# One stacked product in the embedding, and a reordered prologue in the slot experts of a two-layer language-model tower

### Which function is being tuned?

```python
# embedding: 179 columns from a table, 77 from the interpolated STFT magnitudes
word_embeds = emb_table[input_ids]
up = _linear_interp_last(feat, L)                  # 9 frames -> 512 tokens
stft_enc = up.T @ proj_w.T + proj_b
h = concatenate([word_embeds, stft_enc], axis=-1)  # 16 x 512 x 256
...
# last layer: top 2 of 16 experts, 64 slots per expert and batch
g = softmax(x @ w_router)
top_k_probs, positions, indices, expert_inputs = dispatch(x, g, cap=64)
o = (silu(expert_inputs @ w_gate) * (expert_inputs @ w_fc)) @ w_proj
h = h + collect(o, indices, positions, top_k_probs)
```

### Which lines change?

One product per token tile, and another order in the slot experts.

In the embedding the table and the projected frames are stacked in one tile of 74 rows, zero where they don't meet, and the one-hot and the interpolation weights in another, so that one product of 256 columns makes a token tile. GpSimd clears the stacked tile first. VectorE now copies the odd token tiles, ScalarE the even ones.

In the slot experts the identity comes from the stage before. SyncE loads the first eight slot tiles ahead of the router's weights and constants. VectorE and GpSimd normalise all four remaining batches before the first slot tile's multiplication, without waiting for the constants. TensorE and ScalarE take the first slot tiles ahead of the routed turning. GpSimd's power operations no longer stand between scatters and gathers. Pair 7 is routed 6 slot tiles earlier, and the additions of four pairs start earlier.

```diff
+            for k in range(2):
+                sp.dma_start(mix[V:ROWS_IN, k, :], A["interp"][:, :]).then_inc(interp_in, 16)
+            sp.wait_ge(table_set, 1)
+            sp.dma_start(table[0:V, :, 0:D_EMB], A["emb"][:, :].unsqueeze(1).to_broadcast([V, B, D_EMB])).then_inc(bias_in, 16)
+            sp.dma_start(table[V + FRAMES:ROWS_IN, :, D_EMB:D], A["proj_b"][:, :].unsqueeze(1).to_broadcast([1, B, D_STFT])).then_inc(bias_in, 16)
...
-            sp.dma_start(pfb[0:FRAMES, :, :], S["frames"].rearrange("(b t) j -> t b j", t=FRAMES)).then_inc(pf_back, 16)
+            sp.dma_start(table[V:V + FRAMES, :, D_EMB:D], S["frames"].rearrange("(b t) j -> t b j", t=FRAMES)).then_inc(pf_back, 16)
...
+            nc.gpsimd.memset(table[:, :, :], 0.0).then_inc(table_set, 1)
...
+            def take_tokens(j, k):
+                for q in range(1, TPB, 2):
+                    dve.wait_ge(tok_ready, j * 8 + k * 4 + q + 9)
+                    nc.vector.tensor_copy(H[:, bass.ds(j * 8 + k * 4 + q, 1), :].squeeze(1), tok[:, q, 0:D]).then_inc(tok_read, 1)
...
-                        pe.wait_ge(tok_copied, j * 8 + k * 4 + q + 1)
-                        nc.tensor.matmul(tok[:, q, 0:D_EMB], onehot[:, k, q * P:(q + 1) * P], emb[:, :],
-                                         start=True, stop=True)
-                        nc.tensor.matmul(tok[:, q, D_EMB:D], interp[:, q * P:(q + 1) * P],
-                                         pfb[:, bass.ds(j * 2 + k, 1), :].squeeze(1),
-                                         start=True, stop=True).then_inc(tok_ready, 1)
+                        pe.wait_ge(tok_read if q % 2 else tok_copied, j * 4 + k * 2 + q // 2 + 1)
+                        nc.tensor.matmul(tok[:, q, 0:D], mix[:, k, q * P:(q + 1) * P],
+                                         table[:, bass.ds(j * 2 + k, 1), :].squeeze(1), start=True, stop=True).then_inc(tok_ready, 1)
...
-    STEPS = (-5, 14)
-    ADD_FROM = (29, 54, 66, 78, 90, 102, 116)
+    STEPS = (-5, 8)
+    ADD_FROM = (28, 44, 62, 74, 87, 102, 116)
...
-            for dst, name in ((ident[:, :], "ident"), (wr[:, :, :], "w_router")):
-                sp.dma_start(dst, A[name]).then_inc(loaded, 16)
-            for dst, name in ((iota, "iota128"), (base, "batch_row"), (strict_f, "strict")):
-                sp.dma_start(dst[:, :], A[name]).then_inc(consts_in, 16)
...
             for n in range(XT):
                 load(n)
+            sp.dma_start(wr[:, :, :], A["w_router"]).then_inc(loaded, 16)
+            for dst, name in ((iota, "iota128"), (base, "batch_row"), (strict_f, "strict")):
+                sp.dma_start(dst[:, :], A[name]).then_inc(consts_in, 16)
...
-            norm.power(nc, pool, 0)
-            norm.power(nc, pool, 1)
+            for b in range(B - ROUTED):
+                norm.power(nc, pool, b)
             scatter(FIRST, 0, PT)
-            gather(0, 0, 2)
-            norm.power(nc, pool, 2)
-            gather(0, 2, 4)
-            norm.power(nc, pool, 3)
-            gather(0, 4, PT)
+            gather(0, 0, PT)
...
-            pe.wait_ge(loaded, 32)
-            turn_row(ROUTED, 0)
-            turn_row(ROUTED, 1)
             turn(0)
             turn(1)
             gate_up(0)
             turn(2)
             gate_up(1)
+            pe.wait_ge(loaded, 16)
+            turn_row(ROUTED, 0)
+            turn_row(ROUTED, 1)
...
+            for p in range(FIRST, PAIRS):
+                for k in range(5):
+                    ahead(p, k)
             dve.wait_ge(consts_in, 48)
...
-            for k in range(5):
-                ahead(FIRST, k)
             gated(0)
             gated(1)
             for n in range(N):
                 if n + 2 < N:
                     gated(n + 2)
-                for k in range(19):
+                for k in range(5, 19):
```

More of the change, by code:

```diff
@@ L72, in embed_tokens @@
         proj_w = m.sb("proj_w", [V, FREQS, D_STFT])
-        emb = m.sb("emb", [V, D_EMB])
+        ROWS_IN = V + FRAMES + 1
         pf = m.sb("pf", [HALF, 2, D_STFT])
-        pfb = m.sb("pfb", [FRAMES + 1, B, D_STFT])
-        interp = m.sb("interp", [FRAMES + 1, T])
+        table = m.sb("table", [ROWS_IN, B, D])
         ids_row = m.sb("ids_row", [V, 2, T], I32)
-        onehot = m.sb("onehot", [V, 2, T])
+        mix = m.sb("mix", [ROWS_IN, 2, T])
         spec = m.ps("spec", [V, 2, 512])
@@ L87, in embed_tokens @@
         onehot_ready, tok_ready, tok_copied = m.sem("onehot_ready"), m.sem("tok_ready"), m.sem("tok_copied")
+        table_set, tok_read = m.sem("table_set"), m.sem("tok_read")
         block = ctx.enter_context(nc.Block())
@@ L112, in _ @@
                                  ).then_inc(ids_in[k], 16)
+        @block.gpsimd
+        def _(pool):
+            nc.gpsimd.memset(table[:, :, :], 0.0).then_inc(table_set, 1)
         @block.vector
@@ L133, in _, with mark_tokens @@
             nc.vector.sem_inc(onehot_ready, 2)
-            with dve.Fori(0, PAIRS) as j:
+            def mark_tokens(j, k):
+                dve.wait_ge(ids_in[k], j * 16 + 16)
+                dve.wait_ge(tok_ready, j * 8 + k * 4 + 4)
+                nc.vector.tensor_scalar(mix[0:V, k, :], ids_row[:, k, :], part_id[:, 0:1], None, ALU.is_equal
+                                        ).then_inc(onehot_ready, 1)
+            def take_tokens(j, k):
+                for q in range(1, TPB, 2):
+                    dve.wait_ge(tok_ready, j * 8 + k * 4 + q + 9)
+                    nc.vector.tensor_copy(H[:, bass.ds(j * 8 + k * 4 + q, 1), :].squeeze(1), tok[:, q, 0:D]).then_inc(tok_read, 1)
+            mark_tokens(0, 0)
+            mark_tokens(0, 1)
+            with dve.Fori(0, PAIRS - 1) as j:
                 for k in range(2):
[L136 to L140, removed]
+                    take_tokens(j, k)
+                    mark_tokens(j + 1, k)
+            for k in range(2):
+                take_tokens(PAIRS - 1, k)
         @block.scalar
@@ L155, in _ @@
                 for k in range(2):
-                    for q in range(TPB):
+                    for q in range(0, TPB, 2):
                         act.wait_ge(tok_ready, j * 8 + k * 4 + q + 9)
@@ L174, in _ @@
             pe.wait_ge(mag_ready, 1)
-            pe.wait_ge(weights_in, 32)
+            pe.wait_ge(weights_in, 16)
             for h in range(2):
@@ L180, in _ @@
                 mm.then_inc(proj_ready, 1)
-            pe.wait_ge(bias_in, 16 * B)
-            pe.wait_ge(interp_in, 16)
+            pe.wait_ge(bias_in, 32)
+            pe.wait_ge(interp_in, 32)
             pe.wait_ge(pf_back, 16)
-            pe.sem_inc(tok_copied, 4)
+            pe.sem_inc(tok_copied, 2)
+            pe.sem_inc(tok_read, 2)
             with pe.Fori(0, PAIRS) as j:
@@ L1416, with masked_attention @@
 ROUTED = 12
-def masked_attention(nc, A, S, H, read_slot, weight):
+def masked_attention(nc, A, S, H, ident, read_slot, weight):
     GH = 4
@@ L1458, in masked_attention @@
         m = Bufs(nc, ctx, "ma")
-        wkv, wq, ident = m.sb("wkv", [P, 2, 2 * D]), m.sb("wq", [P, 2, D]), m.sb("ident", [P, P])
+        wkv, wq = m.sb("wkv", [P, 2, 2 * D]), m.sb("wq", [P, 2, D])
         strict, ones, iota = m.sb("strict", [P, P]), m.sb("ones", [P, P]), m.sb("iota", [P, KEEP])
@@ L2171, in _, with top2_experts @@
             copy_sums(GROUPS - 1)
-def top2_experts(nc, A, S, H, read_slot, weight, out):
+def top2_experts(nc, A, S, H, ident, read_slot, weight, out):
     N, PAIRS, PT, XT, GR = SLOT_ROWS // P, B // 2, 2 * TPB, 8, 8
     FIRST = ROUTED // 2
-    STEPS = (-5, 14)
-    ADD_FROM = (29, 54, 66, 78, 90, 102, 116)
+    STEPS = (-5, 8)
+    ADD_FROM = (28, 44, 62, 74, 87, 102, 116)
     with ExitStack() as ctx:
@@ L2182, in top2_experts @@
         wgu, wd = m.sb("wgu", [P, E2, 2, 2 * I2]), m.sb("wd", [P, E2, D])
-        ident, wr = m.sb("ident", [P, P]), m.sb("wr", [P, 2, E2])
+        wr = m.sb("wr", [P, 2, E2])
         iota, base = m.sb("iota", [P, P]), m.sb("base", [P, TILES])
@@ L2410, in _ @@
                 act.dma_start(wd[:, es, :], A["ex_down"][:, es, :]).then_inc(w_in[c], 16)
-            copy_row(ROUTED, 0)
-            copy_row(ROUTED, 1)
             copy_x(0)
@@ L2417, in _ @@
             silu(1)
+            copy_row(ROUTED, 0)
+            copy_row(ROUTED, 1)
             for n in range(N):
@@ L2602, in build @@
         with nc.sbuf_tensor("read_slot", [P, 2, TILES], I32) as read_slot, nc.sbuf_tensor("weight", [P, 2, TILES], F32) as weight:
-            masked_attention(nc, A, S, H, read_slot, weight)
-            top2_experts(nc, A, S, H, read_slot, weight, out)
+            with nc.sbuf_tensor("l1_ident", [P, P], F32) as ident:
+                masked_attention(nc, A, S, H, ident, read_slot, weight)
+                top2_experts(nc, A, S, H, ident, read_slot, weight, out)
 def shape_constants():
```

### Where does the old version spend its time?

The page is one execution under the profiler, slowest core; times in us unless marked ns, Lnnn a source line. Parts: engine busy times, 40 slices in busy tenths (PEclk is TensorE's granted clock), DMA queues, the critical chain, the costliest instruction groups (busy, mean ns, idle before and its releaser), DMA issues. The chain is left out here.

```text
span 3559.0 us, 60125 instructions
## 1 busy us (share of the span) xinstructions
PE 3119.9 (88%) x21796; PEld 1814.0 (51%) x21797; DVE 1868.2 (52%) x3747; ACT 1372.9 (39%) x2112; POOL 1192.9 (34%) x1199
## 2 busy tenths in 40 slices
PE   6947999999987999978999995479999999986795
PEld 6623444555444665645566662244444454443684
DVE  2035777777653545111111116668888888852343
ACT  2224555555542222312222224224454555443453
POOL 0047777787741001600000007201223324220575
PEclk9978999999998999989999997779999999976897
DMA  0000000000004000444433112600000000003496
GB/s 18 18 13 1 1 1 1 1 1 1 1 1 163 1 1 13 160 165 141 158 104 114 46 41 85 201 33 1 4 7 10 6 12 9 8 9 113 144 296 200
DMA packets 139934, 204.80 MB, mean 58 GB/s; under 512 B 21559, under 2 KB 118038, under 8 KB 135049
## 3 DMA queue, kind: packets, MB, share of 16 engines
q1 hardware_dynamic: 88457, 114.42, 9.6%
q0 software_dynamic: 23040, 56.40, 5.1%
q10 hardware_dynamic: 28224, 30.95, 2.6%
HBM read 119.59 MB, written 92.84 MB: 60 GB/s over the span
## 5 line engine op out<-in xcount | busy, mean ns | idle before, releaser
L482 ACT ACTIVATE dif_prob<-dif_score 128x2048 f32<-128x2048 f32 (+1 forms) x192 | 306.3, 1595 | 309.3 <-PE dif_score L554 309.3
L442 POOL TENSOR_TENSOR dif_rr<-dif_ss,dif_rms_half_neg 128x16 f32<-128x16 f32 x128 | 386.3, 3018 | 10.0
L2107 ACT ACTIVATE ma_prob<-ma_score 102x2048 f32<-102x2048 f32 x128 | 240.6, 1880 | 263.6 <-PE ma_score L1674 263.6
L363 DVE RECIPROCAL dif_rden<-dif_den 128x512 f32<-128x512 f32 x64 | 214.7, 3355 | 203.8 <-PE dif_den L568 203.7
L722 DVE TENSOR_TENSOR ro_hs<-ro_gs,ro_pU 128x512 f32<-128x512 f32 x96 | 66.0, 687 | 451.5 <-ACT ro_gs L692 451.5
L1858 DVE TENSOR_REDUCE ma_qtok<-ma_score 128x8 f32<-128x1632 f32 x128 | 237.7, 1857 | 58.7 <-PE ma_score L1665 58.5
L450 POOL TENSOR_SCALAR_AFFINE_SELECT dif_prob<-dif_prob 128x512 f32<-128x512 f32 x256 | 183.0, 729 | 241.1 <-ACT dif_prob L482 241.1
L568 PE MATMUL dif_o<-dif_prob,dif_v 128*32 128x512 f32 (+3 forms) x2048 | 195.5, 454 | 26.6 <-DVE dif_yh L365 21.7
L648 PE MATMUL ro_pG<-t_rows,ro_xT 128*128 x384 | 186.6, 609 | 27.8 <-DMA t_rows<-in_ro_gu_dram 27.8
L554 PE MATMUL dif_score<-dif_turned 16*128 16x512 f32 (+3 forms) x2048 | 195.8, 475 | 10.5 <-ACT dif_prob L482 8.0
L662 PE MATMUL ro_pD<-t_rows,ro_hT 128*128 x768 | 185.3, 385 | 13.4 <-DMA t_rows<-in_ro_down_dram 11.9
(11 more groups left out here) (352 smaller groups left out, 6207.9 us busy)
## 6 DMA issues: line engine op xcount, KB each, us to landing
t_rows<-in_ro_gu_dram SPq DMA_DIRECT2D x32, 1024.0 KB, 5.2
t_rows<-in_ro_down_dram POOLq DMA_DIRECT2D x32, 512.0 KB, 4.5
scratch_slots_x<-ma_zeros SPq DMA_DIRECT2D x16, 1024.0 KB, 10.8
se_xt<-scratch_slots_x SPq DMA_DIRECT2D x128, 128.0 KB, 4.4
scratch_slots_y<-se_o SPq DMA_DIRECT2D x128, 128.0 KB
scratch_sorted_x<-sh_zeros SPq DMA_DIRECT2D x12, 1024.0 KB, 10.5
scratch_sorted_y<-t_rows ACTq DMA_DIRECT2D x96, 128.0 KB, 1.7
t_rows<-scratch_sorted_x ACTq DMA_DIRECT2D x92, 128.0 KB, 2.1
```

The costliest lines, as they stand in the source:

```text
L363: nc.vector.reciprocal(rden[:, :], den[:, :]).then_inc(rden_ready, 1)
L442: nc.gpsimd.tensor_tensor(rr[:, c], ss[:, c], half_neg[:, :], ALU.pow).then_inc(rms_ready, 1)
L482: nc.scalar.activation(prob[:, s, :, 0:WIDTH[s]], score[:, :, 0:WIDTH[s]], ACT.Exp, scale=HD ** 0.5).then_inc(exp_done, 1)
L2107: nc.scalar.activation(prob[0:HALF_KEEP, kc, :, :], score[0:HALF_KEEP, :, :], ACT.Exp, scale=HD ** -0.5).then_inc(exp_done, 1)
```

### What were the times without the change?

| what | value |
| --- | --- |
| median of 3 runs | 3558.44 us (3554.74 to 3561.48) |
| profiled execution: its own time, and its span | 3560.64 us, 3559.0 us |
| TensorE busy, weight load | 3119.9 us (88%), 1814.0 us |
| VectorE, ScalarE, GpSimd busy | 1868.2 us, 1372.9 us, 1192.9 us |
| embedding's token tiles, from the first product to the last copy | 77.47 to 175.75 us |
| slot experts, from the first DMA issue to the end | 3242.68 to 3559.0 us |
| mean granted clock over the span | 0.936 |

### Did it help?

New time over old: 0.9845, so faster.

The kernel after takes 3502.69 us (median of 3 runs, 3496.25 to 3510.03), the kernel before 3558.44: a ratio of 0.9845 with a 95% interval of 0.981 to 0.9879, or 55.8 us less. The profiled execution took 3496.25 us.

The account below looks back on a forecast made before the run. Both changed stages lie on the path by themselves, since a barrier ends every stage; TensorE paces the embedding, and VectorE's wait for GpSimd holds the slot tiles. 3558 - 26 (embedding) - 28 (slot experts) = 3504 us, between 3488 and 3524.

Parts of the forecast that it names:

- one term: Embedding: one stacked product per token tile saves 26 us of the whole time in the forecast's sum.
- the other: Slot experts: the new order saves 32 us together, 28 in the sum, with perhaps 4 given back by the additions.
- TensorE sets the embedding's pace, and the stages add up: Embedding: gapless products take 1.52 us per token tile; a barrier ends every stage, so both stages' savings add up.
- The size of that saving: Embedding: 0.42 us saved on each of 64 tiles, about 27 us, or 22 if columns go slower; 26 in the sum.
- the split of the old products: Embedding: a column costs about 1.27 ns per pass, a pass 0.22 us besides; one 256-column product about 1.1 us.
- The wait of 23.87 us for GpSimd's power disappears: Slot experts: VectorE's 23.87 us wait behind 20 indirect DMA issues goes, with about 3 us of norms in the loop.
- The first multiplication comes 5 us earlier: Start of slot experts: VectorE's 13.0 us constant wait goes, four norms take 18.5 us; start near 3262 instead of 3267.46.
- The additions give back perhaps 4 us: Slot experts: additions from slot tile 44 on may meet a gather that is behind, giving back perhaps 4 us.
- The way to a slower time: Slot experts: GpSimd falls behind for good, stopping every slot tile about 1 us on each of 64; 3565 us, slower: 0.03.

### Why the time was right and two of its terms were not

The main cause of the measured 55.8 us is the embedding: its token tiles no longer alternate between products of different row counts. The new embedding put alone into the old kernel gave 44.4 us, the new slot experts alone 11.1. In the traces the embedding is 43.1 us shorter. With its one product cut in two it lost 11.2 us of that when both had the same 74 rows, and 32.1 more when one of them took 64. The forecast of 3504 us against 3502.69 came this close by luck: one term was 17 us too small and the other 12 (by the traces) to 17 (by the medians) too large.

- **TensorE sets the embedding's pace, and the stages add up.** Right. The token tiles went from 1.52 to 0.85 us, the next stage began 43.1 us earlier, and the two parts timed alone make 55.5 of the 55.8 us. Clearing the stacked tile and its loads hid under the transform, as said: the first token product started at 77.22 us, before at 77.47.
- **The size of that saving: 26 us forecast, 43 measured.** The step that failed is the split of the old products into 1.27 ns per column and pass and 0.22 us fixed per pass, and then the new product's 1.1 us with the fixed part kept. The new product shows no fixed part: 0.853 us per tile ((131.47 - 78.57) / 62, from ScalarE's first and last steady copy) over two passes of 256 columns is 1.67 ns per column, and passes of 77 columns elsewhere in the stage run at nearly the same (below). With the product cut in two of the same 74 rows, a tile took 1.02 us; with one of the two on 64 rows, 1.54, about the 1.52 of the kernel before. So of what looked fixed, 0.17 us per tile was the second product and 0.52 the change of the number of rows, 0.26 for each of two changes on average. That the old pair of 64 and 10 rows paid this same price is inferred, from the nearly equal tile times and from a weight load that starts late in both traces; the runs changed 74 and 64. Behind a change of rows from one product to the next, both traces show a weight load that starts only with its own product, after 0.40 us of nothing. The Trainium skill's page "TensorEngine Tiling (Array Packing)", section Key Properties, says that "Changing tiling mode (not just tile) drains the TensorE". The trace would agree if products of 74, 64 and 10 rows run in different modes, which no run here shows. Whether it is a drain or the load that can't start early, these runs don't tell apart.
- **The trace of before had the counter-evidence.** The same stage's projection runs 132 passes of 77 columns in 17.21 us, all with 64 rows: 0.130 us a pass, that is 1.69 ns per column with the load included. A fixed 0.22 us per pass can't be true of TensorE there, so it had to belong to something that differs between the two streams: the alternation is one such thing, the width of the weights (72 against 128 columns) another. The cut product, with the width kept, settles it for the alternation.

The rows of that check, the projection in the timeline of the kernel before:

```profile
53.84 17.21 PE L178 MATMUL tok_pproj<-tok_proj_w,tok_mag 64*72 64x77 f32 x132 [5.95 <-ACT tok_mag L153]
```

- **The wait of 23.87 us for GpSimd's power disappears.** Right: the longest wait of its kind is now 1.5 us, and by slot tile 45 the stage runs 28.6 us ahead of the old one, against 32 forecast.
- **The first multiplication comes 5 us earlier.** It came 3.2 us earlier. The four norms took 18.4 us, as forecast at 4.63 each, but the constant now loads behind the slot tiles and VectorE waited another 2.95 us for it. Nor did the stage gain the 3.2 us whole: the first slot tile's copy-out came 1.4 us earlier. TensorE stood 8.72 us there for the router's weights, and the routed turning now comes between the first gate products and the first down product; that these took the rest was not tried alone. The prediction had neither load as a wait.
- **The additions give back perhaps 4 us.** The prediction saw that the earlier additions might meet a late gather, and mis-sized it: they gave back 12. The additions from slot tile 44 on met a gather that GpSimd had not yet issued; it did so 7.9 us after VectorE had begun to wait, since both scatters and the first pair's gathers, 48 issues at about 1.28 us, stand before it. VectorE waited 12.14 us, TensorE 10.38, and the lead fell from 28.6 to 16.0 us between slot tiles 45 and 48. With the additions put back to the old slot tiles the stage took 288.2 us instead of 301.3. So the change, as made, gives away nearly half of what its reordering wins.
- **The way to a slower time,** GpSimd behind for good and every slot tile stopped, didn't come: TensorE stood 15.0 us for VectorE's multiplications in the whole stage, 10.38 of it at once, and the last slot tile's copy kept a lead of 17.4 us. (The prediction's 1 us on each of 64 tiles would make 3568 us from its 3504, not the 3565 it wrote.)

### What carries over to other kernels?

Before a fixed cost per product is read from two products of different width, look whether they also differ in rows, and check the cost against a run of like products in the same trace. Short products that alternate between row counts are worth trying as one stacked product, with zeros where they don't meet: here a column of the padded product cost 1.67 ns a pass, like the 1.69 of an unpadded one, and each change of rows 0.26 us. All of this was measured at the slower of the two rates told below; what a change of rows costs at the faster one was not tried. Where an engine's other work stands behind an operation in program order, as VectorE's multiplications did behind the additions, the operation is free to move earlier only if what it waits for comes earlier too; read the row of issues ahead of it, not the room that the faster loop has made.

### What did the runs show of the hardware that was not expected?

The embedding's products ran at 1.67 ns per column and pass although the granted clock reads 1.00 there, in the stretch from 78 to 100 us of both traces. The row of the kernel after (stretch, its length, each engine's busy time, granted clock, DMA share, GB/s):

```profile
78.00:100.00 22.00, 22.00 (x54) 17.34 (x53) 7.49 (x19) 4.98 (x13) 0.00 (x0) 1.00 0.14 42
```

In the slot experts of the kernel before, 256 columns took about half of that: the down product, two passes, took 0.43 us from its start to the next product's (3460.18 to 3460.61 us), 0.84 ns per column, also at a granted clock of 1.00. The rate changed in the next stage of the kernel after. Timeline of the weight loads between passes of 512 columns, after:

```profile
150.70 0.33 PEld L555 LDWEIGHTS dif_work<-dif_wqk,dif_xT 128*128 128x128 f32 x1 [0.52 <-issue]
151.56 0.33 PEld L555 LDWEIGHTS dif_work<-dif_wqk,dif_xT 128*128 128x128 f32 x1 [0.52 <-issue]
152.41 0.33 PEld L555 LDWEIGHTS dif_work<-dif_wqk,dif_xT 128*128 128x128 f32 x1 [0.52 <-issue]
153.07 0.19 PEld L555 LDWEIGHTS dif_work<-dif_wqk,dif_xT 128*128 128x128 f32 x1 [0.33 <-issue]
153.50 0.19 PEld L555 LDWEIGHTS dif_work<-dif_wqk,dif_xT 128*128 128x128 f32 x1 [0.24 <-issue]
153.93 0.19 PEld L555 LDWEIGHTS dif_work<-dif_wqk,dif_xT 128*128 128x128 f32 x1 [0.24 <-issue]
```

The passes stand 0.86 us apart and then 0.43, from about 152.4 us on; TensorE had run these products since 147.98 us. The granted clock reads 1.00 on either side of the change, from 147 to 152.4 us and from 152.4 to 158 us. So a granted clock of 1.00 does not by itself tell the rate here, and the embedding ran at the slower of two rates, a factor of two apart, throughout. A factor of two is also what lies between TensorE's two clock levels, 1.2 and 2.4 GHz, but that the slower rate is the lower level is not shown. Why the embedding stayed at it was not tried.

The unchanged stages between took from 3058.5 to 3080.0 us. The two executions of the kernel after differ there by 18.8 us, 14.7 of it in the masked attention: 987.9 us at a granted clock of 0.90 with TensorE busy for 888.8 us in the one, 973.2 us at 0.92 with 873.6 us in the other. That spread is as large as the slot experts' whole gain.
